# Causal attention block on one core: the mask of diagonal score tiles moves from TensorE to VectorE, and the order of all engines is rehearsed with other durations and charges

### Which function is being tuned?

```python
xn = _layernorm(x, axis=-1)
q, k, v = xn @ Wq, xn @ Wk, xn @ Wv          # 32, 8 and 8 heads of 16
q, k = _apply_rope(q, cos, sin), _apply_rope(k, cos, sin)
k_h, v_h = jnp.repeat(k, 4, axis=1), jnp.repeat(v, 4, axis=1)
scores = jnp.einsum('bhqd,bhkd->bhqk', q, k_h) / math.sqrt(16)
causal = jnp.triu(jnp.ones((t, t), dtype=bool), k=1)
scores = jnp.where(causal[None, None], jnp.finfo(scores.dtype).min, scores)
ctx = jnp.einsum('bhqk,bhkd->bhqd', jax.nn.softmax(scores, axis=-1), v_h)
s = ctx.transpose(0, 2, 1, 3).reshape(b, t, 512) @ Wo
g = _silu(jnp.einsum('bsd,od->bso', xn, ternary_quantize_groupwise(weight)))
x = x + s * g
```

### Which lines change?

Two things are changed. First, the four mask matmuls of each pair of heads are gone. VectorE's one TENSOR_REDUCE over a diagonal unit is replaced by one tensor_tensor_reduce for each head, which adds a bf16 mask held in SBUF to the scores, multiplies by -1, takes the minimum and writes the elementwise result back into the bank. Tiles off the diagonal keep the reduction. The 8 selections by GpSimd that built the old mask become one, and TensorE waits for fewer of the constants at its start. Second, `plan()` rehearses with other durations, adds a drain and a lead time wherever the tiling of TensorE changes, and picks by keys that are numbers for each kind of step, with terms for a change of tiling, for going on with a product already begun, for rounds of values, and for how much work the reading engine has left.

```diff
-URGENT = 0.9
-HOP = 0.15
+
 ARRIVALS = {("x", 0): 3.6, ("x", 1): 7.0, ("x", 2): 9.0, ("x", 3): 11.0, ("w", 0): 8.5, ("weight", 0): 14.0}
-TURNS_FOR = {"PE": ("rows", "back", "q_turn", "k_turn", "value", "x_turn", "project", "max", "score", "w_turn", "linear",
-                    "out", "merge"),
-             "ACT": ("deviation", "normalise", "x_out", "v_out", "k_split", "q_out", "k_out", "rows", "drain", "w_out",
-                     "merge", "score", "gate"),
-             "DVE": ("rotate", "k_rest", "q_rest", "invert", "moments", "back", "gate", "join", "finish", "add", "scales", "max",
-                     "signs"),
-             "POOL": ("rope_sum", "split", "mask", "quantise", "add"),
-             "SP": ("fetch", "store", "load", "w_fetch", "x_again", "write")}
+LANDING = {"load": 2.3, "store": 4.2, "fetch": 3.1, "w_fetch": 5.4, "x_again": 3.1, "write": 2.1}
+TILES = {"max": "pairs", "score": "pairs", "value": "columns"}
+LEAD = {"pairs": 0.105, "columns": 0.03, "full": 0.105}
+DRAIN = 0.09
+PE_HOP, HOP = 0.2, 0.06
+
+
+
+
+
+TURNS_FOR = {"PE": {"rows": -2.76, "back": 0.05, "q_turn": -0.18, "k_turn": -0.12, "value": -0.4, "x_turn": -15.8,
+            "project": 0.63, "max": -1.81, "score": -0.46, "w_turn": 3.2, "linear": 0.7, "out": 0.6,
+            "merge": 7.8},
+    "ACT": {"deviation": 0.17, "normalise": 0.04, "x_out": -4.8, "v_out": -3.9, "k_split": 0.3, "q_out": 5.2,
+            "k_out": 12.9, "rows": -2.66, "drain": 8.6, "w_out": 1.02, "merge": -2.25, "score": 8.8,
+            "gate": 8.94},
+    "DVE": {"rotate": 2.7, "k_rest": 5.47, "q_rest": 0.84, "invert": 4.7, "moments": 6.36, "back": -5.02,
+            "gate": 0.4, "join": 5.14, "finish": 5.6, "add": 6.4, "scales": 8.2, "max": 12.9, "signs": 7.9},
+    "POOL": {"rope_sum": 0, "split": 1, "mask": 5.9, "quantise": 4.7, "add": 3.7},
+    "SP": {"fetch": 0, "store": 1, "load": 2, "w_fetch": 3, "x_again": 4, "write": 5}}
+CHANGE, GO_ON, MORE_ROUNDS, AFTER_ROUND, AT_FIRST = 2.19, 2.79, -1.6, -2.08, -6.68
+SHORT, HURRY, SLOPE = {"max": 1.47, "score": 0.63}, {"max": 3.31, "score": 7.7}, {"max": 1.17, "score": 0.39}
+FED = {"max": "DVE", "score": "ACT"}
+FIRST = ("q_turn", "k_turn", "x_turn", "project")
+
+
+def pair_time(w):
+    return max(0.111, 0.00045 * w)
...
-            add("PE", "max", (n, s, p, h), (max(0.19, w * 0.00045) + 0.13 * diagonal(s, h)) * both,
+            add("PE", "max", (n, s, p, h), pair_time(w) * both,
                 [("SP", "load", n), ("ACT", "k_out", last_tile)], "unit", [taken])
-            add("DVE", "max", (n, s, p, h), w * both * 0.00209 + 0.15,
+            taking = 2 * both * (w * 0.00104 + 0.11) if diagonal(s, h) else w * both * 0.00209 + 0.15
+            add("DVE", "max", (n, s, p, h), taking,
...
+    def turn(kind, args, takes):
+        key = TURNS_FOR["PE"][kind] + CHANGE * (TILES.get(kind, "full") != tiles)
+        if kind in FED:
+            fed[kind] = [x for x in fed[kind] if x[1] not in known]
+            left = max(0.0, until[FED[kind]] - now) + sum(x[0] for x in fed[kind])
+            key += SLOPE[kind] * left - HURRY[kind] * (left < SHORT[kind])
+        elif kind in ("linear", "out", "project") and not takes:
+            key -= GO_ON
+        elif kind == "value":
+            more = ahead["PE"]["value"][-2:-1]
+            key -= AFTER_ROUND * (last == "value") + MORE_ROUNDS * any(come(x[2]) for x in more)
+        if kind in FIRST and args[0] < SPAN:
+            key += AT_FIRST + FIRST.index(kind)
+        return key
...
-                key = (rank, 0.0)
-                if e == "PE" and kind in ("max", "score"):
-                    to = "DVE" if kind == "max" else "ACT"
-                    mine = left(to, kind)
-                    key = (-1 if mine < URGENT else rank - 0.5 * (kind == "score"), mine)
-                if e == "PE" and kind in FIRST and args[0] < SPAN:
-                    key = (-9 + FIRST.index(kind), 0.0)
-                if e == "PE" and kind in ("linear", "out", "project") and not takes and args not in LAST_PARTS:
-                    key = (-0.5, 0.0)
-                if e == "PE" and kind in ("rows", "back"):
-                    key = (-2, 0.0)
+                key = turn(kind, args, takes) if e == "PE" else rank
...
-                cost += 0.1 * (MODE.get(kind, "full") != mode)
-                mode = MODE.get(kind, "full")
-                if kind in ("max", "score"):
-                    to = "DVE" if kind == "max" else "ACT"
-                    reading = next(x[1] for x in steps[to][kind] if x[0] == args)
-                    waiting.append((kind, reading, (to, *step)))
+                ready, split, hop = max([known[f] for f in needs], default=0.0), TILES.get(kind, "full"), PE_HOP
+                if split != tiles:
+                    begin = max(until[e] + DRAIN, now) + LEAD[split]
+                else:
+                    begin = max(until[e], ready + LEAD[split], now + LEAD[split] * (now - until[e] > 1e-6))
+                tiles, last = split, kind
+                if kind in FED:
+                    fed[kind].append((reading[kind][args], (FED[kind], *step)))
             orders[e].append(step)
-            until[e] = now + cost
-            known[(e, *step)] = now + cost + HOP + LANDING.get(kind, 0.0) * (e == "SP")
-            times += [until[e], known[(e, *step)]]
+            until[e] = begin + cost
+            known[(e, *step)] = begin + cost + hop
+            times |= {until[e], known[(e, *step)]}
...
+            pool.affine_select(out=causal[:, W - P:W], in_=causal[:, W - P:W], compare_op=ALU.is_ge, fill=LOWEST, base=0,
+                               pattern=[[-1, P]], channel_multiplier=1).then_inc(made, 1)
...
             def maximum(n, s, p, h):
+                if (n, s, p, h) == MAXES[0]:
+                    dve.wait_ge(made, 5)
                 b = unit_banks("max", n, s, p, h)
                 dve.wait_ge(max_scored, MAX_AT["max", n, s, p, h] + 1)
                 wait(dve, split_done, n - 1)
                 to = m_neg[:, n % 2, h, :, :].rearrange("p r (q s) -> p q r s", q=PAIRS)[:, pair_slice(p), :, s % SPAN]
-                dve.tensor_reduce(to, pair_view(b, p, keys(s, h)), AX.X, ALU.max, negate=True).then_inc(max_taken, 1)
+                w = keys(s, h)
+                if not diagonal(s, h):
+                    dve.tensor_reduce(to, pair_view(b, p, w), AX.X, ALU.max, negate=True).then_inc(max_taken, 1)
+                    return
+                for i in range(len(pairs_in(p))):
+                    for r in range(2):
+                        scores = bank[:, b + r, i * w:(i + 1) * w]
+                        last = dve.tensor_tensor_reduce(scores, scores, causal[:, W - w:W], -1.0, -LOWEST, ALU.add, ALU.min,
+                                                        accum_out=to[:, i, r:r + 1])
+                last.then_inc(max_taken, 1)
...
-                diag = diagonal(s, h)
                 for i, q in enumerate(pairs_in(p)):
                     for r in range(2):
                         rows = row_half(r, KD)
                         last = pe.matmul(bank[:, b + r, i * w:(i + 1) * w],
                                          qst[rows, buf, q, s % SPAN * P:(s % SPAN + 1) * P],
-                                         kst[rows, g, h * W:h * W + w], start=True, stop=not diag)
-                    for a in range(2 * diag):
-                        for r in range(2):
-                            rows = row_half(r, ROW)
-                            last = pe.matmul(bank[:, b + r, (i + 1) * w - P:(i + 1) * w], one_of_two[rows, a, :],
-                                             above[rows, a, :], start=False, stop=(a == 1))
+                                         kst[rows, g, h * W:h * W + w], start=True, stop=True)
                 last.then_inc(max_scored, 1)
...
-            pe.wait_ge(made, 12)
+            pe.wait_ge(made, 2)
```

More of the change, by code:

```diff
@@ L136, in all_steps @@
         add("ACT", "normalise", (t,), 0.6, [("DVE", "invert", t)] + [("PE", "x_turn", t - 2)] * (t >= 2))
-        add("PE", "x_turn", (t,), 0.45, [("ACT", "normalise", t)], "misc", [("ACT", "x_out", t)])
+        add("PE", "x_turn", (t,), 0.43, [("ACT", "normalise", t)], "misc", [("ACT", "x_out", t)])
         add("ACT", "x_out", (t,), 0.6, [("PE", "x_turn", t)])
         for i in range(2 * DC):
-            add("PE", "project", (t, i), 0.87 if i < DC else 0.44, [("ACT", "x_out", t), ("w", 0)], None if i else "unit",
+            add("PE", "project", (t, i), 0.854 if i < DC else 0.43, [("ACT", "x_out", t), ("w", 0)], None if i else "unit",
                 [("ACT", "v_out", t)])
@@ L153, in all_steps @@
         for c in range(DC):
-            add("PE", "linear", (t, c), 0.87, [("ACT", "x_out", t), ("ACT", "w_out", DC - 1)], None if c else "misc",
+            add("PE", "linear", (t, c), 0.854, [("ACT", "x_out", t), ("ACT", "w_out", DC - 1)], None if c else "misc",
                 [("DVE", "gate", t)])
@@ L162, in all_steps @@
```

(81 more changed lines are left out.)

4 lines of the change are left out of this document (2 added, 2 removed).

### What did one profiled run look like?

How to read it: one execution, slowest core, us unless ns; L and a number is a source line. 1 busy time by engine, 2 the same in 40 slices (tenths; PEclk the granted TensorE clock), 3 DMA queues, 4 the chain that set the end, 5 groups by cost and what they waited for, 6 DMA issues and landing times.

```text
span 388.1 us, 7062 instructions
## 1 busy us (share of the span) xinstructions
PE 354.8 (91%) x2560; PEld 167.8 (43%) x2560; DVE 248.0 (64%) x340; ACT 203.6 (52%) x282; POOL 79.6 (21%) x135
## 2 busy tenths in 40 slices
PE   1999798897998999999999999999988988999984
PEld 0557464554444445443444443334343433434331
DVE  1697897874136565767787776667686767651015
ACT  2454522325665345563465657666657446765841
POOL 4023331202221122122201303031210301114130
PEclk9999999998799999999999999999999969999999
DMA  8500462003112220222110222212030000000002
GB/s 263 210 27 3 125 104 46 5 5 112 19 33 37 44 41 15 38 43 41 25 23 3 36 61 59 42 58 42 29 73 0 6 0 5 2 1 3 2 0 110
DMA packets 11920, 17.36 MB, mean 45 GB/s; under 512 B 2352, under 2 KB 4144, under 8 KB 11888
## 3 DMA queue, kind: packets, MB, share of 16 engines
q1 hardware_dynamic: 10544, 16.26, 17.9%
q10 hardware_dynamic: 1344, 0.66, 0.6%
HBM read 8.26 MB, written 2.36 MB: 27 GB/s over the span
## 4 chain that ended last, share of the span: by engine, by line
PE 82%; DVE 5%; ACT 4%; DMA 3%; issue 3%; SPq 2%; POOL 0%; ACTq 0%; DVEq 0%
PE bank L934 18%; PE bank L896 13%; PE bank L920 13%; PE bank L865 11%; PE bank L951 8%; PE bank L978 7%; PE bank L902 4%; DVE m_neg L767 3%; PE bank L884 2%; PE bank L942 2%; SPq L515 2%; DMA w_qkv<-L_attn_Wv 2%; ACT probs L670 2%; DMA qst<-q_high 1%; PE bank L966 1%
## 5 line engine op out<-in xcount | busy, mean ns | idle before, releaser
L767 DVE TENSOR_REDUCE m_neg<-bank 128x2 f32<-128x1024 f32 (+3 forms) x160 | 176.0, 1117 | 72.6 <-PE bank L902 44.6
L670 ACT ACTIVATE probs<-bank 128x1024 f32<-128x1024 f32 (+2 forms) x160 | 147.5, 939 | 90.2 <-PE bank L920 89.5
L896 PE MATMUL bank<-kst,qst 48*128 48x512 f32 (+3 forms) x384 | 78.1, 415 | 4.6 <-ACT probs L670 1.9
L934 PE MATMUL bank<-probs,v_all 128*32 128x512 f32 (+3 forms) x768 | 80.4, 501 | 0.2
L920 PE MATMUL bank<-qst,kst 50*128 50x512 f32 (+3 forms) x384 | 70.6, 406 | 6.2 <-DVE m_neg L767 4.5
L896 PEld LDWEIGHTS bank<-kst,qst 48*128 48x128 f32 x384 | 37.3, 187 | 63.3 <-issue 58.6
L599 POOL TENSOR_SCALAR_AFFINE_SELECT probs<-probs 128x512 f32<-128x512 f32 x64 | 40.5, 634 | 117.8 <-ACT probs L670 117.6
L920 PEld LDWEIGHTS bank<-qst,kst 50*128 50x128 f32 x384 | 34.5, 188 | 48.3 <-issue 47.3
L865 PE MATMUL bank<-w_qkv,xnT 128*128 128x256 f32 (+1 forms) x128 | 50.4, 520 | 3.2 <-DMA w_qkv<-L_attn_Wv 2.0
L902 PE MATMUL bank<-above,one_of_two 64*128 64x128 bf16 x512 | 36.8, 224 | 0.0
L951 PE MATMUL bank<-w_linT,xnT 128*128 128x512 f32 x64 | 36.7, 660 | 0.0
(11 more groups left out here) (65 smaller groups left out, 220.5 us busy)
## 6 DMA issues: line engine op xcount, KB each, us to landing
x_ring<-L_attn_x SPq DMA_DIRECT2D x16, 256.0 KB, 3.1
qst<-q_high SPq DMA_DIRECT2D x64, 64.0 KB, 2.3
qst<-q_low SPq DMA_DIRECT2D x32, 64.0 KB, 2.3
out<-x_ring SPq DMA_DIRECT2D x8, 256.0 KB, 2.1
w_qkv<-L_attn_Wq SPq DMA_DIRECT2D x1, 1024.0 KB, 7.2
probs<-L_ffn_weight SPq DMA_DIRECT2D x1, 1024.0 KB, 10.6
w_qkv<-L_attn_Wo SPq DMA_DIRECT2D x1, 1024.0 KB, 5.4
qst<-m_home SPq DMA_DIRECT2D x32, 8.0 KB
```

What stands on the lines that cost most here:

```text
L670: act.activation(to, pair_view(b, p, w), ACT.Exp, scale=SM_SCALE).then_inc(exp_done, 1)
L767: dve.tensor_reduce(to, pair_view(b, p, keys(s, h)), AX.X, ALU.max, negate=True).then_inc(max_taken, 1)
L896: last = pe.matmul(bank[:, b + r, i * w:(i + 1) * w], qst[rows, buf, q, s % SPAN * P:(s % SPAN + 1) * P], kst[rows, g, h * W:h * W + w], s ...
L934: last = pe.matmul(bank[j * 2 * HD:(j + 1) * 2 * HD, ACC_BANK, W - w:W], v_all[:, g, kt, :], probs[:, r % PROBS, j, W - w:W], start=(kt == ...
```

### How long did it take before?

| | |
|---|---|
| median of 3 runs | 392.95 us (390.15 to 394.98) |
| profiled execution | 389.82 us, span 388.1 us |
| TensorE busy, matmuls | 354.8 us, 91% of the span, 2560 instructions |
| VectorE busy | 248.0 us, 64%, 340 instructions |
| ScalarE busy | 203.6 us, 52% |
| GpSimd busy | 79.6 us, 21% |
| mean granted TensorE clock | 0.982 |

### Did it help?

Faster: a run takes 7.4% less time than it did.

The kernel after takes 363.17 us (median of 4 runs, 362.87 to 364.05) against 392.04 us for the kernel before, a ratio of 0.926 with a 95% interval of 0.920 to 0.933: 29 us faster. The profiled execution has a span of 361.0 us. Left out of all medians as slow are three executions over 1.5% above the fastest of their kernel, at 378.30 us for one variant and at 395.89 and 396.34 us for the kernel before beside it.

The account below looks back on a forecast made before the run. The prediction took TensorE, busy 91% of the span, to bound the kernel. From 392.95 us it took 13 for mask matmuls, added 4 for VectorE and took 8 for the order: 376 us, with 8 chances in 10 for 365 to 388.

Parts of the forecast that it names:

- the order was put at 8 us: TensorE's order of work: pricing changes of tiling by measurement should save 5 to 10 us, taken as 8.
- the old schedule had little idle time left except at its ends: Whole schedule before the change: little idle left except at the ends, a reason to take 8 us for the order.
- The second claim: TensorE's paired tiling: leaving and re-entering costs 0.1 to 0.2 us, some hundreds of times; measured pricing saves 5 to 10.
- The mask matmuls, put at 13 us: TensorE, line 902: all 512 mask matmuls go; the chain charges about 15 us, of which 13 were taken as real.
- 36.8 us was called a sum that overlaps: TensorE's mask matmuls: their summed 36.8 us were said to overlap, since they run four at a time.
- VectorE's added work, put at 14 to 25 us and a charge of 4: VectorE's diagonal reductions: 160 more instructions add at most 25 us, perhaps 14; 4 us charged for load and held banks.
- The fixed cost of an instruction: VectorE's reductions: about 0.155 us fixed for each instruction, beside 1.04 ns an element.
- The start, put at no gain: Start of the kernel: gains nothing, because the first projection waits for its weights.
- The other side: Second half: new instructions cost VectorE 25 us or more and it sets the pace, about 402 us; slower by over 2%: 0.05.
- VectorE would near 85% there: Second half of the kernel: VectorE's load nears 85% but remains below TensorE's.

Follow-up runs that it names:

- the variant with 371 changes: The kernel after with only the keys' term for a change of tiling set to zero, the rehearsal still charging each change's time: 375.51 us, ratio 0.962.

### Why was the prediction right in direction and too small in size?

The main cause of the measured 29 us is the new order of work. With the new order alone, and the masks still on TensorE, the kernel took 374.75 us against 394.13 for the kernel before beside it: 19.4 us, and 17.7 to 24.6 by the interval of the ratio. The mask on VectorE alone, in the old order, took 387.48 us: 6.6 us, and 3.3 to 9.8 by its interval. Each part added to the other gives 11.6 us for the mask (374.75 to 363.17) and 24.3 us for the order (387.48 to 363.17), so the order is the larger part whichever comes first. The steps add up to 31 us and not 29 because the kernel before took 392.04 us beside the kernel after and 394.13 beside the variants. TensorE and its idle time in the four kernels, from one profiled execution each:

| | median time us | span of the profiled execution us | TensorE busy us | TensorE idle us |
|---|---|---|---|---|
| before | 392.04, and 394.13 beside the variants | 388.1 | 354.8 | 33.3 |
| mask on VectorE, old order | 387.48 | 384.3 | 345.2 | 39.1 |
| new order, masks on TensorE | 374.75 | 374.2 | 351.6 | 22.6 |
| after (both) | 363.17 | 361.0 | 336.4 | 24.6 |

**The step that failed: the order was put at 8 us, and it brings 19.4.** The prediction took it from two claims. The first was that the old schedule had little idle time left except at its ends. That was read from the busiest stretch, 160 to 200 us, where TensorE has 39.91 of 40 us. Summed over the whole span it was idle for 33.3 us, most of it before 120 and after 280 us. By stretch, in us:

| TensorE idle | 0 to 120 | 120 to 280 | 280 to the end |
|---|---|---|---|
| before | 16.4 | 1.7 | 15.3 |
| new order, masks on TensorE | 13.3 | 0.7 | 8.6 |
| after (both) | 14.7 | 1.0 | 8.9 |
| after with two other thresholds, 315 changes | 13.8 | 7.1 | 13.6 |

The new order, with the same instructions, has 10.7 us less of it, out of the 13.9 us between the two spans, and 6.7 of them after 280 us. The "ends" that the prediction set aside were where the gain lay, and they were not short. The traces account for these 13.9 us; the rest of the 19.4 is that the profiled execution of the kernel before was quicker than its median.

**The second claim, that pricing the change of tiling would save by fewer changes, was wrong as well.** Counted in the two orders, TensorE changes its tiling 351 times before and 341 times after. At 0.19 us for two changes, which is what a lone step of the output projection shows, ten fewer are worth about 1 us. Two variants of the new order show that the count does not rule: with 315 changes the kernel took 372.2 us, with 341 it took 363.2, and with 371 it took 375.5. The variant with 315 has the busy time of the kernel after (336.2 against 336.4 us) and 9.9 us more idle time, by which its span is longer. That a change costs something is plain all the same: a step of the output projection by itself takes 1.05 us on the chain and each further one 0.86. The Trainium skill, in "TensorEngine Tiling (Array Packing)", section "Tiling Modes", says that changing the tiling mode drains TensorE; the trace agrees with that rule, with 0.19 us more for a step that goes in and out of the full tiling.

**What fills the idle time** is known in part. The groups of score products, in the kernel before, with the new order alone, in the kernel after, and in the variant with 315 changes, show in the last column how long TensorE stood idle before them:
```profile
L920 PE MATMUL bank<-qst,kst 50*128 50x512 f32 (+3 forms) x384 | 70.6, 406 | 6.2 <-DVE m_neg L767 4.5
L937 PE MATMUL bank<-qst,kst 50*128 50x512 f32 (+3 forms) x384 | 73.4, 421 | 0.9 <-DVE m_neg L784 0.3
L935 PE MATMUL bank<-qst,kst 50*128 50x512 f32 (+3 forms) x384 | 73.5, 420 | 2.9 <-DVE m_neg L779 1.4
L935 PE MATMUL bank<-qst,kst 50*128 50x512 f32 (+3 forms) x384 | 69.9, 406 | 6.6 <-ACT probs L678 3.9
```
Over the whole span the waits of TensorE that the profile names fell with the new order alone from 6.6 to 3.0 us for VectorE and from 17.4 to 10.4 us for ScalarE. So TensorE waits less for both, and the larger part of what is gone was for ScalarE; after 280 us alone it is 3.2 us for each. VectorE does get its scores sooner: the join of the last block's maxima came at 344.8 us in the kernel before and comes at 321.2 with the new order alone, and from 280 to 320 us TensorE was idle for 5.3 us and is for 1.0. In the variant with 315 changes only two thresholds differ from the kernel after: a product for the maxima is hurried when VectorE has less than 0.9 us of work left, as in the kernel before, instead of 1.47, and one for the probabilities when ScalarE has less than 0.9 instead of 0.63. That took back 9.1 of the 29 us. Its named waits are 7.2 us longer for ScalarE (17.8 against 10.6) and 2.4 us longer for VectorE (8.1 against 5.7). Which of the two thresholds does it is open, as they were not changed one at a time, and an early join doesn't settle it either: in the variant with 371 changes it came at 314.0 us, and that kernel took 375.5 us.

The measured durations do little by themselves: rehearsed with them and with the charges, but choosing by the old rules on every engine, the kernel took 383.0 us against 387.5 with the old rehearsal. They make the rehearsal a guide, though. `plan()` also works out when the rehearsed kernel ends (PLANNED): 343.2 us for the kernel after, and with the same durations 353.8 with 315 changes, 354.4 with 371 and 363.7 with the old rules. These are 10.6, 11.2 and 20.5 us more than for the kernel after; measured were 9.1, 12.3 and 19.8 more. The keys are numbers with two decimals, as if fitted together, so that changing one or two of them costs 9 to 12 us says little on what these keys do. How much each brings stays open.

**The mask matmuls, put at 13 us, held in the new order.** There taking them away without putting any mask in their place gives 374.75 - 361.78 = 13.0 us, and with VectorE's work in their place 11.6. The prediction's own net was 13 - 4 = 9 us. In the old order only the net was measured, 6.6 us, or about 9 at a like clock: TensorE's busy time fell by 9.6, but its idle time rose by 5.8 and VectorE's share of the chain from 5% to 14%. The clock has a part in this that can't be separated: the mean granted clock was 0.963 in that execution and 0.982 in the profiled one of the kernel before. So the two orders' values of the mask, 6.6 and 11.6 us, are not shown to differ. One reading on the way was wrong without harm: 36.8 us was called a sum that overlaps, but it is the busy time with overlap already taken out; 512 matmuls of 224 ns sum to 115 us.

**VectorE's added work, put at 14 to 25 us and a charge of 4:** its busy time rose by 17.1 us against the kernel before, and by 20.5 against the kernel after without a mask. Its price in the new order is 363.17 - 361.78 = 1.4 us, from medians that were not taken side by side; it may be up to the 4 us that was charged. The fixed cost of an instruction was estimated at 0.155 us; from the timeline a new tensor_tensor_reduce starts every 0.25 us at 128 keys and every 0.385 us at 256, which leaves about 0.12 us beside 1.04 ns an element. It is a pair of instructions, the second of which reads the accumulator and mostly overlaps the next. The Trainium skill, in "VectorE: DVE Perf Modes", section "Two Vector instructions with no wait between them", states that an operation with an accumulator output is two instructions; the trace agrees, with 256 reads of 142 ns each.

**The start, put at no gain, held:** the first projection waits for its weights in both kernels and starts at 9.7 us in both. **The other side**, VectorE setting the pace in the second half and 402 us, did not come: from 160 to 200 us VectorE is busy for 34.57 of 40 us, and TensorE for all 40. That VectorE would near 85% there was right, with 86% measured, and TensorE stayed the limit.

Term by term, the order was put at 8 us and measured at 19.4, the matmuls at 13 and 13.0, VectorE's charge at 4 and 1.4. The measured terms add up to 31.0 us because each is a difference of the same few medians, so that sum is no check of its own. The order is 11.4 of the 14.0 us by which they exceed the 17 us that the prediction's terms come to.

### What carries over to other kernels?

Before sizing what a new order can bring, add up the bottleneck engine's idle time over the whole span, the first and last third above all, and not only in the stretch where it is full: here that sum was 33 us, and the gain came out of it. A part must be measured from both sides: the order was worth 19.4 us with the masks on TensorE and 24.3 with them on VectorE, and the matmuls 6.6 us in the old order and 11.6 in the new, with the spread of the runs and the clock large enough to cover the difference of either pair. In a list scheduler the thresholds at which the slower readers are fed can matter more than the number of mode changes: moving two of them, to fewer changes of tiling, cost 9.1 us. And once the rehearsal has measured durations, compare orders by the end that it works out: here it ranked four orders as the chip did.

### What did the runs show of the hardware that was not expected?

The granted clock falls for a while between 40 and 120 us in every profiled execution, and here more in that of the kernel after than in that of the kernel before; in the old order it also falls once between 280 and 320 us (0.91 there in the kernel before). From 80 to 100 us, in the kernel before and in the kernel after:
```profile
80.00:100.00 20.00, 17.27 (x103) 10.40 (x103) 10.02 (x12) 9.36 (x16) 3.00 (x6) 0.85 0.16 57
```
```profile
80.00:100.00 20.00, 17.05 (x93) 8.07 (x90) 12.96 (x46) 11.72 (x17) 4.93 (x9) 0.62 0.29 74
```
A mean of 0.62 is a stretch spent mostly at 1.2 GHz, the lower level, and for the rest at 2.4: in the kernel after it is 0.50 throughout from 85 to 100 us. In the 20 us ahead of it TensorE was busy for 18.16 us in the kernel before and for 19.59 in the kernel after; in the 5 us of this stretch in which the mean leaves 1.00 it was busy for only 3.00 us in the kernel before (90 to 95 us, clock 0.91) and 3.76 in the kernel after (80 to 85 us, clock 0.96). Over the span (1 - 0.982) x 388.1 = 7.0 us of TensorE's clock were withheld before and (1 - 0.962) x 361.0 = 13.7 after. That doesn't hold from one kernel to the other in general: other executions of the kernel before had mean clocks from 0.960 to 0.985 and took 397.43 to 388.99 us, the time going up as the clock went down, while two of the kernel after at 0.975 took 363.24 and 364.05 us and two at 0.962 and 0.963 took 363.10 and 362.87. What makes the clock fall was not tried.

Adding a bf16 mask from SBUF to float32 scores in the bank, and writing the sum back, costs VectorE no more for an element than the plain reduction over them: from 128 to 256 keys the distance between starts grows by 0.135 us, 1.05 ns an element, against 1.04 for the reduction (1223 ns at 1024 elements, 690 at 512).
